# Gated attention: denominators inverted on 16 rows and spread by a product; output products of the first half among the gates of the second

## The chip, the cores and the metric

The kernel runs on one core of a Trainium2 chip. The metric is device microseconds of one execution. A core has five engines with an instruction stream each: TensorE (PE in the rows; its weight loads are PEld), VectorE (DVE), ScalarE (ACT), GpSimd (POOL) and SyncE (SP, which here only issues DMAs). They are ordered against each other by semaphores alone: an instruction adds to one when it is done, another engine waits for its value.

## The reference, cut to what matters

The whole program is six layers with a layer norm before and an addition behind each. The change lies in the fifth, a gated attention without softmax, over a context of 2048 rows (2 x 1024), with 1024 query rows of 512 features in 2 halves (one per batch):

```
q    = query @ Wq.T                          # 16 heads of 32
gate = sigmoid(query @ Wg.T + bg)
q, k = feature_map(q), feature_map(k)        # where(x > 0, x + 1, exp(x))
kv_summary = einsum('bhsd,bhse->bhde', k, v)
k_sum = k.sum(axis=-2)
z    = 1.0 / (einsum('bhld,bhd->bhl', q, k_sum)[..., None] + EPS)      # EPS 1e-6
attn = einsum('bhld,bhde->bhle', q, kv_summary) * z
out  = attn * gate @ Wo.T
```

The sixth layer is a feed-forward with block-wise 8-bit rounding: each block of 32 values is divided by its largest absolute value over 448, rounded, and multiplied back, for rows and for weights, ahead of each of three products (gate, up, down).

## The kernel before

Each layer is a function. `gated_cross_attention(c)` makes keys and values of the context. All that follows, from the query products of the fifth layer to the end of the program, is one block of `mx_feed_forward(c)`, so that both layers' work can be interleaved; each engine's order in it is written out by hand, and the line numbers of the rows are those of its calls.

Products that need full precision are made of float32r parts: a tensor is split into a high part (a copy on ScalarE) and a low part (raw minus high, on VectorE or GpSimd), and `product_of_parts` (lines 248 to 250) makes three passes, so that a tile of 128 x 512 over 512 features is 12 passes. Other products are plain float32, which the trace shows as two records each.

The work around the change, in the order of TensorE's stream:

- **Summaries.** Eight tiles of normed rows are turned, and kv and key sums are made in banks 0 to 3. VectorE masks them with `e.blocks` to block-diagonal 128 x 128 tiles: `e.kv` (L2859), and `e.ksum` (L2861), in which each of the 32 columns of a head holds the head's key sum.
- **Query products.** `JOBS` is eight pairs (n, m): half n of the tokens, chunk m of 128 features (4 heads). Job j is 12 passes into bank 4 + j % 2; ScalarE makes exp(min(x, 0)) in `e.ex`, VectorE the query result `e.qF` (L2866). Job j waits for the query result of j - 2. Behind job j stands `denominator(j - 1)` (L2961), one float32 product into bank j % 2. As `e.ksum` repeats a head's sum in 32 columns, the result has the denominator already spread over the 128 rows of the chunk. VectorE adds 1e-6 (`shift`, L2839) and takes reciprocals of 128 x 512 values (`inverse`, L2843): four between the query results (`INVERSES`), four among the gates (`LATE_INVERSES`).
- **Gates.** Job j is 12 passes into bank 6 + j % 2; behind it `numerator(j)` (L2968), a float32 product of `e.kv` and `e.qF` into bank 2 + j % 2, which waits for the gated product of j - 2. ScalarE makes the sigmoid in `e.gF` (L3072). VectorE turns one chunk of feed-forward weights (`turn_weights`, L2812), takes an inverse where one stands there, multiplies gate by inverse (`e.gz`, L2879) and then by the numerator (L2882). The turned weights are split: high part on ScalarE (`high_turned`), low part on GpSimd (`lows(range(W_FIRST))`, eight chunks).
- **Output products.** Eight tiles t of 128 tokens, four float32 products each (L3015), into bank 6 + t % 2, the banks of the gates. Tile t waits for the gated products of its half and, from t = 2, for the addition of tile t - 2; tile 0 also for the last gate. VectorE adds the tile to `c.x` (L2885), measures it (`measure_dve`, L135 to L139), GpSimd takes the root, and VectorE scales tile t - 1 to `c.xn` (`scale_by_blocks`, L150).
- **Rounding of the rows.** A unit is two tiles of `c.xn`. `unit_scales(u)` finds the block scales and divides (L2587 to L2620), `unit_round(u)` rounds and multiplies back (L2604 to L2620). Unit 0's scales come behind tile 2, its rounding behind the addition of tile 4. TensorE turns tiles 0 and 1 (`FIRST`, L2937) ahead of output tile 7, ScalarE copies them to high parts, VectorE makes the low parts (`low`, L2800), behind tile 5.
- **Feed-forward.** Steps s = 0 to 31 make a gate and an up product each (24 passes, `up`); from s = 8 a down product too. Step s waits for the low part of its turned tile. Ahead of steps 2, 4 and 6 TensorE turns the two tiles of the next unit. VectorE's scales and rounding of unit 1 + s/2 stand in steps 0, 2 and 4.

## Time and profile before

| | us |
|---|---|
| median of 3 runs | 1945.07 (1944.83 to 1945.47) |
| profiled execution | 1949.54 |
| its span, first to last instruction | 1947.8 |
| TensorE busy in the span | 1845.8 (95%) |
| VectorE busy | 1275.5 (65%) |
| ScalarE busy | 701.8 (36%) |
| GpSimd busy | 403.4 (21%) |
| mean granted clock of TensorE | 0.979 of 2.4 GHz |

The shares are means over six layers with different limits; what matters for the change is read from the stretch after 1548 us. An engine's record starts when it begins to work on an instruction; "[0.94 <-DVE e_gF L2882]" behind a record is the idle time of the engine before it and what ended it. The clock of a stretch is the share of full speed that was granted; it has two levels, 1.2 and 2.4 GHz, so that a mean between 0.5 and 1 is a mix of both.

### The profile page before, as it was taken

The page shows a single profiled execution, that of the slowest core. Times are in us where ns is not written, and L with a number is a line of the kernel's source. Part 1 is how long each engine was busy: PE and PEld are TensorE (multiplying, and loading weights), DVE is VectorE, ACT ScalarE, POOL GpSimd, SP SyncE. Part 2 cuts the span into 40 slices and gives each one's busy share as a digit, 9 for nine tenths or more (in the row PEclk, how much of TensorE's full clock was granted, in tenths as well). Part 3 has the DMA queues.
Part 4 walks back from the last instruction along what each step waited for, and adds up shares of the span by engine and source line. Part 5 has one row for each costly group of instructions (what it writes and reads, how often), then busy time and mean ns, then how long its engine had stood idle before and what let it go on. Part 6 is the DMA issues. An engine that isn't in the chain of part 4 may idle for free. (4 is left out here: it accounts for less than half of the span.)

```text
span 1947.8 us, 24670 instructions
## 1 busy us (share of the span) xinstructions
PE 1845.8 (95%) x9304; PEld 1384.6 (71%) x9304; DVE 1275.5 (65%) x2133; ACT 701.8 (36%) x1123; POOL 403.4 (21%) x306
## 2 busy tenths in 40 slices
PE   7999999899999999989999999999989999799998
PEld 5777886444443568758888888888878875678887
DVE  5334755665761666676787787687763398866766
ACT  3302232344445468733342342342334331212211
POOL 0000100211200258720121121111200011443532
PEclk9999998999999899999999999999999999899999
DMA  5102222232321311133122222313212100101101
GB/s 217 44 0 70 87 71 51 54 74 69 81 68 29 102 66 65 44 115 97 64 92 76 93 88 100 97 60 117 92 35 76 65 23 22 60 28 44 44 1 43
DMA packets 90374, 132.57 MB, mean 68 GB/s; under 512 B 11264, under 2 KB 54272, under 8 KB 88720
## 3 DMA queue, kind: packets, MB, share of 16 engines
q1 hardware_dynamic: 90256, 131.00, 21.4%
q8 instruction: 74, 1.21, 0.3%
q14 instruction: 44, 0.36, 0.1%
HBM read 97.21 MB, written 14.75 MB: 57 GB/s over the span
## 5 line engine op out<-in xcount | busy, mean ns | idle before, releaser
L802 DVE TENSOR_REDUCE b_nm<-ps 128x1 f32<-128x1024 f32 x128 | 153.1, 1219 | 91.1 <-PE ps L790 91.1
L1288 ACT ACTIVATE b_pr<-ps 128x512 f32<-128x512 f32 x256 | 133.5, 603 | 135.4 <-PE ps L1200 135.2
L248 PE MATMUL ps<-d_x_high,d_w_high 128*128 128x512 f32 x384 | 154.6, 403 | 1.7 <-issue 1.7
L249 PE MATMUL ps<-d_x_low,d_w_high 128*128 128x512 f32 x384 | 149.9, 390 | 0.0
L250 PE MATMUL ps<-d_x_high,d_w_low 128*128 128x512 f32 x384 | 149.9, 390 | 0.0
L2249 POOL TENSOR_TENSOR d_sqsum<-d_sqsum,d_sq 128x512 f32<-128x512 f32 x32 | 46.1, 1445 | 467.8 <-ACT d_sq L2161 467.5
L1212 PE MATMUL ps<-b_pr,b_VS 128*64 128x512 f32 x512 | 131.2, 636 | 0.0
L1745 POOL TENSOR_TENSOR c_h<-c_h,c_w_row 128x512 f32<-128x512 f32 x64 | 105.7, 1657 | 50.5 <-DMA c_w_row<-w_rows 27.8
L1200 PEld LDWEIGHTS ps<-b_qS,b_kS 98*128 98x128 f32 x256 | 44.1, 193 | 78.5 <-issue 52.3
L1200 PE MATMUL ps<-b_qS,b_kS 98*128 98x512 f32 x256 | 93.2, 447 | 6.9 <-ACT b_pr L1288 3.5
L790 PE MATMUL ps<-b_kS,b_qS 96*128 96x512 f32 x256 | 82.7, 408 | 5.9 <-DVE b_nm L802 4.5
L248 PEld LDWEIGHTS ps<-d_x_high,d_w_high 128*128 128x128 f32 x384 | 72.3, 188 | 17.3 <-issue 2.1
L250 PEld LDWEIGHTS ps<-d_x_high,d_w_low 128*128 128x128 f32 x384 | 72.2, 188 | 15.6
L249 PEld LDWEIGHTS ps<-d_x_low,d_w_high 128*128 128x128 f32 x384 | 72.4, 189 | 13.5
L1761 DVE TENSOR_TENSOR c_h<-ps,c_sq 128x512 f32<-128x512 f32 x64 | 44.3, 692 | 47.4 <-PE ps L250 25.3
L1212 PEld LDWEIGHTS ps<-b_pr,b_VS 128*64 128x64 f32 x512 | 32.3, 141 | 58.0 <-issue 51.1
L2361 DVE TENSOR_TENSOR d_y<-ps,d_y 128x512 f32<-128x512 f32 x56 | 38.7, 691 | 48.4 <-PE ps L250 48.4
L248 PE MATMUL ps<-f_gT_high,f_x_high 128*128 128x512 f32 x128 | 55.5, 434 | 14.0 <-issue 7.2
L2143 ACT ACTIVATE d_kF<-ps 128x512 f32<-128x512 f32 x32 | 19.1, 596 | 128.6 <-PE ps L250 128.6
L790 PEld LDWEIGHTS ps<-b_kS,b_qS 96*128 96x128 f32 x256 | 47.6, 194 | 20.5 <-DVE b_nm L802 10.9
L1096 POOL COPY b_VS<-b_V 128x256 f32<-128x256 f32 x32 | 12.0, 406 | 238.0 <-PE ps L1212 205.0
L3048 ACT ACTIVATE f_hF_high<-ps 128x512 fp32r<-128x512 f32 x32 | 19.0, 598 | 108.9 <-PE ps L2937 108.9
(441 smaller groups left out, 5027.8 us busy)
## 6 DMA issues: line engine op xcount, KB each, us to landing
b_kS<-b_k_parts SPq DMA_DIRECT2D x96, 128.0 KB, 2.3
f_rows<-d_fw SPq DMA_DIRECT2D x24, 512.0 KB, 2.8
f_w<-f_rows SPq DMA_DIRECT2D x12, 1024.0 KB, 4.8
c_w_row<-w_rows SPq DMA_DIRECT2D x16, 512.0 KB, 3.5
b_qS<-b_q_parts SPq DMA_DIRECT2D x96, 64.0 KB, 2.0
a_convT<-in_convT SPq DMA_DIRECT2D x4, 1024.0 KB, 13.1
d_w<-in_d_wq SPq DMA_DIRECT2D x16, 256.0 KB, 2.8
d_w<-in_d_wk SPq DMA_DIRECT2D x16, 256.0 KB, 3.0
```

Of the source, the lines that this page charges most:

```text
L248: nc.tensor.matmul(out, lhsT[0], rhs[0], start=start, stop=False)
L249: nc.tensor.matmul(out, lhsT[0], rhs[1], start=False, stop=False)
L250: return nc.tensor.matmul(out, lhsT[1], rhs[0], start=False, stop=stop)
L790: last = nc.tensor.matmul(c.ps[:, banks + n, :], qS[s_][0:96, h, t * P:(t + 1) * P], kS[s_][0:96, h, n * BANK:(n + 1) * BANK], start=True, ...
L802: nc.vector.tensor_reduce(nm[:, g % 2, u:u + 1], c.ps[:, banks:banks + 2, :], AX.XY, ALU.max, negate=True).then_inc(job_read, 1)
L1200: nc.tensor.matmul(c.ps[:, 4 + n % BANKS, :], kS[g % 2][0:98, h, k * P:(k + 1) * P], qS[g % 2][0:98, h, :], start=True, stop=True).then_in ...
L1212: last = nc.tensor.matmul(c.ps[2 * DH * hh:2 * DH * (hh + 1), 7, :], VS[:, 2 * (q % 2) + hh, k * VW:k * VW + VPAD], pr[:, (n + hh) % RING, :],
L1288: nc.scalar.activation(pr[:, n % RING, :], c.ps[:, 4 + n % BANKS, :], ACT.Exp).then_inc(exp_done, 1)
L1745: nc.gpsimd.tensor_tensor(h[j % HR][:], h[j % HR][:], head.w_row[e % 2][:, n * BANK:(n + 1) * BANK], ALU.mult).then_inc(hw_done, 1)
L1761: nc.vector.tensor_tensor(h[j % HR][:], c.ps[:, 2 + j % 2, :], sq[:, j % 2, :], ALU.mult).then_inc(h_done, 1)
L2249: nc.gpsimd.tensor_tensor(sqsum[:, tok], sqsum[:, tok], sq[:, b, :], ALU.add).then_inc(sqsum_done, 1)
L2361: nc.vector.tensor_tensor(y[:, t, :], c.ps[:, 2 + j % 2, :], y[:, t, :], ALU.add).then_inc(a_moved, 1)
```

## The change

The denominators are no longer made spread over 128 rows. `e.ksum` gets 16 columns, one per head (masked with the new constant `e.heads`), and the four chunks of a half are summed in one group of four float32 products, `denominators(b)`, into 16 rows of bank b: those of half 0 behind query product 4, those of half 1 behind gate 0. VectorE shifts and inverts 16 x 512 values per half. The inverse is split into a high part (ScalarE) and a low part (VectorE), and `spread_inverse(j)` spreads it to 128 rows by two float32r products with the 0/1 matrix `e.headsT`, into bank j % 2; VectorE multiplies the gate by the spread inverse straight from the bank.

Gates now go in pairs: two gate products, two spreads, two numerators. Behind the numerators of the third and fourth pair stand output tiles 0, 1 and 2, 3, into banks 4 and 5, which the query products have left; tiles 4 to 7 follow as before in banks 6 and 7. VectorE adds and measures tiles 0 and 1 ahead of the gated products of the last pair. The high part of the gate weights moves from the rows of `c.xn` that hold tiles 0 to 3 to those of tiles 4 to 7, since tile 0 is scaled while gates still run.

The eight first weight chunks are turned in two groups of four, and their low parts are made by VectorE (`low_turned`) and no longer by GpSimd. In the tail, the scales of unit 1 come behind tile 5, the low parts of the first turned tiles behind tile 6 (before: behind tile 5), and the scales of units 2 and 3 each one place earlier, behind the rounding of the unit before. SP issues two more loads, `e.heads` ahead of the output weights and `e.headsT_raw` ahead of the first weight rows.

```diff
...
-        self.ksum = c.at("e_ksum", [P, 2, KD, P], F32, 112)
+        self.ksum = c.at("e_ksum", [P, 2, KD, 16], F32, 112)
+        self.heads = c.at("e_heads", [P, KD, 16], F32, 112.5)
...
-        self.z = c.at("e_z", [P, 2 * KD, BANK], F32, 132)
+        self.z = c.at("e_z", [16, 2, BANK], F32, 132)
+        self.z_parts = [c.at("e_z_high", [16, 2, BANK], F32R, 136), c.at("e_z_low", [16, 2, BANK], F32R, 140)]
+        self.headsT_raw = c.at("e_headsT_raw", [16, KD, P], F32, 144)
+        self.headsT = c.at("e_headsT", [16, KD, P], F32R, 146)
...
-        self.wg_parts = [c.at("e_wg_high", [P, KD, DM], F32R, 32), c.at("e_wg_low", [P, KD, DM], F32R, 60)]
+        self.wg_parts = [c.at("e_wg_high", [P, KD, DM], F32R, 40), c.at("e_wg_low", [P, KD, DM], F32R, 60)]
...
+    def e_out_bank(t):
+        return c.ps[:, (4 if t < TT // 2 else 6) + t % 2, :]
...
+            sp.dma_start(e.heads[:], c.dram["e_heads"]).then_inc(in_heads, 16)
             sp.dma_start(e.woT[:], tiled(c.dram["e_woT"])).then_inc(in_wo, 16)
             sp.wait_ge(kv_done, 2)
+            sp.dma_start(e.headsT_raw[:], c.dram["e_headsT"]).then_inc(in_headsT, 16)
...
-            lows(range(W_FIRST))
...
-            def shift(j):
-                dve.wait_ge(den_done, j + 1)
-                nc.vector.tensor_scalar(e.z[:, j, :], c.ps[:, j % 2, :], 1e-6, None, ALU.add).then_inc(z_shifted, 1)
-
-            def inverse(j):
-                dve.wait_ge(z_shifted, j + 1)
-                nc.vector.reciprocal(e.z[:, j, :], e.z[:, j, :]).then_inc(z_ready, 1)
+            def inverse(b):
+                dve.wait_ge(den_done, b + 1)
+                nc.vector.tensor_scalar(e.z[:, b, :], c.ps[0:16, b, :], 1e-6, None, ALU.add).then_inc(z_shifted, 1)
+                dve.wait_ge(z_shifted, b + 1)
+                nc.vector.reciprocal(e.z[:, b, :], e.z[:, b, :]).then_inc(z_ready, 1)
+
+            def low_inverse(b):
+                dve.wait_ge(z_high, b + 1)
+                nc.vector.tensor_tensor(e.z_parts[1][:, b, :], e.z[:, b, :], e.z_parts[0][:, b, :].bitcast(F32),
+                                        ALU.subtract).then_inc(z_low, 1)
+
+            def gate_over_z(j):
+                b, m = JOBS[j]
+                dve.wait_ge(gate_ready, j + 1)
+                dve.wait_ge(spread_done, j + 1)
+                if j >= 2:
+                    dve.wait_ge(ag_done, j - 1)
+                nc.vector.tensor_tensor(e.gz[:, j % 2, :], c.ps[:, j % 2, :], e.gF[:, m, tokens(b)], ALU.mult).then_inc(gz_done, 1)
+
+            def low_turned(i):
+                high_, low_ = weight_parts(i)
+                dve.wait_ge(w_high_done, i + 1)
+                nc.vector.tensor_tensor(low_, turned_weights(i), high_.bitcast(F32), ALU.subtract).then_inc(w_low_done, 1)
+
+            def gated(j):
+                b, m = JOBS[j]
+                dve.wait_ge(gz_done, j + 1)
+                dve.wait_ge(num_done, j + 1)
+                nc.vector.tensor_tensor(e.gF[:, m, tokens(b)], c.ps[:, 2 + j % 2, :], e.gz[:, j % 2, :], ALU.mult).then_inc(ag_done, 1)
+
+            def add_gated(t):
+                dve.wait_ge(e_out_done, t + 1)
+                nc.vector.tensor_tensor(c.x[:, t, :], e_out_bank(t), c.x[:, t, :], ALU.add).then_inc(e_added, 1)
+
+            def measure(t):
+                dve.wait_ge(e_added, t + 1)
+                norm.measure_dve(dve, t)
+                if t >= 1:
+                    norm.scale_by_blocks(dve, t - 1)
...
-                    nc.vector.tensor_scalar(e.ksum[:, b, m, :], e.blocks[:], c.ps[:, 2 * b + m // 2, col + P:col + W],
+                    nc.vector.tensor_scalar(e.ksum[:, b, m, :], e.heads[:, m, :], c.ps[:, 2 * b + m // 2, col + P:col + W],
                                             None, ALU.mult).then_inc(kv_ready, 1)
...
-                if j >= 1:
-                    shift(j - 1)
-                    if j - 1 in INVERSES:
-                        inverse(INVERSES[j - 1])
-            shift(NJ - 1)
-            for j, (b, m) in enumerate(JOBS):
-                turn_weights([j])
-                if j in LATE_INVERSES:
-                    inverse(LATE_INVERSES[j])
-                dve.wait_ge(gate_ready, j + 1)
-                dve.wait_ge(z_ready, j + 1)
-                nc.vector.tensor_tensor(e.gz[:, j % 2, :], e.z[:, j, :], e.gF[:, m, tokens(b)], ALU.mult).then_inc(gz_done, 1)
-                dve.wait_ge(gz_done, j + 1)
-                dve.wait_ge(num_done, j + 1)
-                nc.vector.tensor_tensor(e.gF[:, m, tokens(b)], c.ps[:, 2 + j % 2, :], e.gz[:, j % 2, :], ALU.mult).then_inc(ag_done, 1)
-            for t in range(TT):
-                dve.wait_ge(e_out_done, t + 1)
-                nc.vector.tensor_tensor(c.x[:, t, :], c.ps[:, 6 + t % 2, :], c.x[:, t, :], ALU.add).then_inc(e_added, 1)
-                dve.wait_ge(e_added, t + 1)
+                if j == 4:
+                    inverse(0)
+                elif j == 5:
+                    low_inverse(0)
+            for i in range(NJ // 2):
+                units = range(KD * i, KD * (i + 1)) if i < 2 else []
+                turn_weights(units)
+                if i == 0:
+                    inverse(1)
+                    low_inverse(1)
+                elif i == 3:
+                    for t in range(2):
+                        add_gated(t)
+                        measure(t)
+                for j in (2 * i, 2 * i + 1):
+                    gate_over_z(j)
+                for j in (2 * i, 2 * i + 1):
+                    gated(j)
+                for u in units:
+                    low_turned(u)
+            for t in range(2, TT):
+                add_gated(t)
                 if t == 4:
...
-                norm.measure_dve(dve, t)
-                if t >= 1:
-                    norm.scale_by_blocks(dve, t - 1)
+                measure(t)
                 if t == 2:
                     unit_scales(0)
                 elif t == 5:
+                    unit_scales(1)
+                elif t == 6:
                     for r in FIRST:
                         low(r)
...
-                    unit_scales(1 + s // 2)
                     unit_round(1 + s // 2)
+                    if s < 4:
+                        unit_scales(2 + s // 2)
...
-            def denominator(j):
+            def denominators(b):
+                pe.wait_ge(q_ready, KD * (b + 1))
+                for m in range(KD):
+                    last = nc.tensor.matmul(c.ps[0:16, b, :], e.ksum[:, b, m, :], e.qF[:, m, tokens(b)],
+                                            start=m == 0, stop=m == KD - 1)
+                last.then_inc(den_done, 1)
+
+            def spread_inverse(j):
                 b, m = JOBS[j]
-                pe.wait_ge(q_ready, j + 1)
+                pe.wait_ge(z_low, b + 1)
                 if j >= 2:
-                    pe.wait_ge(z_shifted, j - 1)
-                nc.tensor.matmul(c.ps[:, j % 2, :], e.ksum[:, b, m, :], e.qF[:, m, tokens(b)],
-                                 start=True, stop=True).then_inc(den_done, 1)
+                    pe.wait_ge(gz_done, j - 1)
+                for part in range(2):
+                    last = nc.tensor.matmul(c.ps[:, j % 2, :], e.headsT[:, m, :], e.z_parts[part][:, b, :],
+                                            start=part == 0, stop=part == 1)
+                last.then_inc(spread_done, 1)
...
-                if j == 1:
+                if j == 4:
                     pe.wait_ge(kv_ready, 2 * NJ)
-                if j >= 1:
-                    denominator(j - 1)
-            for j, (n, m) in enumerate(JOBS):
+                    denominators(0)
+
+            def gate(j):
+                n, m = JOBS[j]
                 if j >= 2:
                     pe.wait_ge(gate_ready, j - 1)
-                pe.wait_ge(w_low, 2)
                 for k in range(KD):
                     last = product_of_parts(nc, c.ps[:, 6 + j % 2, :], [w_[:, k, m * P:(m + 1) * P] for w_ in e.wg_parts],
                                             [x[:, k, tokens(n)] for x in e.x_parts], k == 0, k == KD - 1)
                 last.then_inc(gate_done, 1)
-                if j == 0:
-                    denominator(NJ - 1)
-                numerator(j)
-            for t in range(TT):
+
+            def project(t):
                 pe.wait_ge(ag_done, KD * (1 + t // 4))
-                if t == 0:
-                    pe.wait_ge(gate_ready, NJ)
+                if t >= 2:
+                    pe.wait_ge(e_added, t - 1)
+                for k in range(KD):
+                    last = nc.tensor.matmul(e_out_bank(t), e.gF[:, k, t * P:(t + 1) * P], e.woT[:, k, :],
+                                            start=k == 0, stop=k == KD - 1)
+                last.then_inc(e_out_done, 1)
+
+            pe.wait_ge(w_low, 2)
+            for i in range(NJ // 2):
+                gate(2 * i)
+                if i == 0:
+                    denominators(1)
+                gate(2 * i + 1)
+                if i == 0:
+                    pe.wait_ge(headsT_ready, 1)
+                    pe.wait_ge(z_shifted, 2)
+                for j in (2 * i, 2 * i + 1):
+                    spread_inverse(j)
+                for j in (2 * i, 2 * i + 1):
+                    numerator(j)
+                if i == 2:
+                    pe.wait_ge(q_ready, NJ)
                     pe.wait_ge(in_wo, 16)
+                if i >= 2:
+                    for t in (2 * i - 4, 2 * i - 3):
+                        project(t)
+            pe.wait_ge(gate_ready, NJ)
+            for t in range(4, TT):
                 if t == TT - 1:
                     for r in FIRST:
                         turn(r)
-                if t >= 2:
-                    pe.wait_ge(e_added, t - 1)
-                for k in range(KD):
-                    last = nc.tensor.matmul(c.ps[:, 6 + t % 2, :], e.gF[:, k, t * P:(t + 1) * P], e.woT[:, k, :],
-                                            start=k == 0, stop=k == KD - 1)
-                last.then_inc(e_out_done, 1)
+                project(t)
+            pe.wait_ge(ag_done, NJ)
...
+            def high_inverse(b):
+                act.wait_ge(z_ready, b + 1)
+                nc.scalar.activation(e.z_parts[0][:, b, :], e.z[:, b, :], ACT.Copy).then_inc(z_high, 1)
...
+                if j == 5:
+                    high_inverse(0)
+                    act.wait_ge(in_headsT, 16)
+                    nc.scalar.activation(e.headsT[:], e.headsT_raw[:], ACT.Copy).then_inc(headsT_ready, 1)
             for j, (n, m) in enumerate(JOBS):
                 act.wait_ge(gate_done, j + 1)
                 nc.scalar.activation(e.gF[:, m, tokens(n)], c.ps[:, 6 + j % 2, :], ACT.Sigmoid,
                                      bias=e.bg[:, m:m + 1]).then_inc(gate_ready, 1)
-                high_turned(j)
+                if j == 1:
+                    high_inverse(1)
+                if j in (1, 3):
+                    for i in range(2 * j - 2, 2 * j + 2):
+                        high_turned(i)
...
```

## Rows read from the trace of the kernel before

**Rows 1.** Stretches: start:end, length, busy (instructions) of PE, PEld, DVE, ACT, POOL, clock, DMA

```profile
1548.27:1637.57 89.30, 86.76 (x300) 54.84 (x298) 76.69 (x105) 24.59 (x37) 14.71 (x14) 1.00 0.13 48
1652.71:1666.64 13.93, 13.93 (x49) 11.15 (x49) 9.21 (x18) 1.20 (x2) 0.00 (x0) 0.78 0.00 1
1668.65:1679.67 11.02, 11.02 (x49) 9.07 (x50) 10.79 (x24) 1.20 (x2) 0.04 (x1) 1.00 0.00 0
1685.52:1698.44 12.92, 12.92 (x49) 10.46 (x49) 12.92 (x21) 3.05 (x5) 9.82 (x8) 0.84 0.23 83
1713.62:1915.00 201.38, 201.38 (x933) 166.58 (x932) 138.37 (x266) 44.45 (x74) 80.37 (x51) 1.00 0.08 27
```

**Rows 2.** What TensorE waited for, 1548 to 1714 us: total, times, longest

```profile
PE ps L248 <- issue: 7.2, 1, 7.2
PE ps L248 <- DVE f_x_low L2800: 6.8, 3, 4.8
PE ps L2968 <- DVE e_gF L2882: 0.9, 1, 0.9
PE ps L3015 <- DVE e_gF L2882: 0.8, 1, 0.8
```

**Rows 3.** VectorE's busy time in the gate stage (start:end, length, busy, clock, DMA)

```profile
1582.10:1612.18 30.08, 28.05 (x30) 1.00 0.17 57
```

**Rows 4.** Order of time: start, length, instruction; query products (PE), a query result (DVE)

```profile
1551.11 0.39 PE L248 MATMUL ps<-e_x_high,e_wq_high 128*128 128x512 f32 x1
...
1553.84 1.02 PE L2961 MATMUL ps<-e_qF,e_ksum 128*128 128x512 f32 x2
...
1557.46 1.02 PE L2961 MATMUL ps<-e_qF,e_ksum 128*128 128x512 f32 x2
...
1555.32 0.69 DVE L2866 SCALAR_TENSOR_TENSOR e_qF<-ps,e_ex 128x512 f32<-128x512 f32 x1 [2.03 <-ACT e_ex L3069]
```

**Rows 5.** Order of time, TensorE: output products and the first gate product behind

```profile
1608.47 24.27 PE L3015 MATMUL ps<-e_woT,e_gF 128*128 128x512 f32 x56 [0.78 <-DVE e_gF L2882]
...
1634.43 3.70 PE L3015 MATMUL ps<-e_woT,e_gF 128*128 128x512 f32 x8 [0.82 <-DVE x L2885]
...
1637.57 0.79 PE L248 MATMUL ps<-f_gT_high,f_x_high 128*128 128x512 f32 x1
```

**Rows 6.** Groups by line and shape, VectorE: busy us, mean ns, idle before

```profile
L2843 DVE RECIPROCAL e_z<-e_z 128x512 f32<-128x512 f32 x8 | 26.6, 3327 | 0.0
...
L2839 DVE TENSOR_SCALAR e_z<-ps 128x512 f32<-128x512 f32 x8 | 5.4, 673 | 0.0
```

**Rows 7.** Few rows or columns: groups of VectorE; order of time of TensorE

```profile
L1073 DVE MEMSET b_kS<- 2x4096 f32 x1 | 3.5, 3472 | 0.9 <-issue 0.9
...
L2253 DVE MEMSET d_S<- 128x768 f32 x1 | 0.7, 698 | 2.9 <-PEq L3106 2.9
...
684.26 1.04 PE L1532 MATMUL ps<-ident,c_w 128*16 128x128 f32 x8
```

**Rows 8.** Order of time, VectorE: the tail of the norm

```profile
1619.04 0.69 DVE L2885 TENSOR_TENSOR x<-ps,x 128x512 f32<-128x512 f32 x1 [1.16 <-PE ps L3015]
...
1621.35 1.28 DVE L2587 TENSOR_REDUCE f_scale<-xn 128x16 f32<-128x512 f32 x2
...
1624.31 0.68 DVE L2885 TENSOR_TENSOR x<-ps,x 128x512 f32<-128x512 f32 x1
...
1627.21 0.76 DVE L2604 TENSOR_SCALAR f_aux<-xn 128x512 uint32<-128x512 uint32 x2
...
1632.23 0.69 DVE L135 BATCH_NORM_STATS2 stats<-x 128x6 f32<-128x512 f32 x1
...
1635.88 1.28 DVE L2800 TENSOR_TENSOR f_x_low<-ps,f_x_high 128x512 fp32r<-128x512 f32 x2
```

**Rows 9.** Order of time, TensorE: turn of tiles 2 and 3, the product behind

```profile
1650.64 1.09 PE L2937 MATMUL ps<-ident,xn 128*128 128x128 f32 x8 [1.59 <-DVE xn L2620]
...
1652.71 0.80 PE L248 MATMUL ps<-f_gT_high,f_x_high 128*128 128x512 f32 x1 [0.98 <-DVE f_x_low L2800]
```

8 lines of the change are left out of this document (5 added, 3 removed).

## The prediction, made before the changed kernel ran

> **What bounds the kernel now.** I read the busy time and the clock by stretch first, for the stretch from the query products (1548.27 us) to the end; then what TensorE waited for in it; then the order of time of TensorE and of VectorE.
>
> From 1713.62 to 1915.00 us TensorE is busy in every microsecond at the full clock [rows 1], and nothing of that work is touched. So the end is set by the moment at which that dense part begins, and the whole question is how late TensorE is when it gets there. Ahead of it, from 1548.27 to 1637.57 us, it is busy for 86.76 of 89.30 us at clock 1.00 [rows 1]. Its waits there are three, of 0.9 and 0.8 us for the gated product or the gate [rows 2] and of 0.8 ahead of the last output tile [rows 5]. The larger losses lie behind 1637.57 us: 1.6 us for the turn of the third quantised tile [rows 9], 6.8 us in three waits for the low parts of turned tiles (the longest 4.8) and 7.2 us, put down to issue, ahead of the ninth pair of gate and up products [rows 2]; and twice the clock falls to its lower level of 1.2 GHz for a while, seen as a mean of 0.78 and 0.84 [rows 1].
>
> VectorE looks like the busier engine in the gate stage: 28.05 of 30.08 us [rows 3], thanks to the reciprocals, 8 of 3.33 us [rows 6]. But TensorE hardly waits for it there.
>
> **What the change does to TensorE's work.** A product of 12 float32r passes takes 1553.84 - 1551.11 = 2.73 us; with one float32 denominator product behind it the pitch is 1557.46 - 1553.84 = 3.62 us, so that one costs 0.89 [rows 4]. Float32 products in a row cost less: 56 records in 24.27 us, two to a product, 0.86 each, and four make an output tile of 3.44 us [rows 5].
>
> Denominators: eight products become eight products, in two groups of four, 3 x 0.86 + 0.89 = 3.47 us each. That their result has 16 rows gives nothing: eight products with 128x16 weights take 1.04 us [rows 7], eight with 128x128 weights 1.09 [rows 9]. The other end, if cost followed the 16 columns, would be 6.94 x 16/128 = 0.9 us for both, a gain of 6.0; no row supports it.
>
> Spread of the inverses: new, 16 float32r products over 16 rows with 512 columns. The nearest row is a float32r pass of the gates, 2.73/12 = 0.23 us [rows 4]: 3.6 us in all, on TensorE's path. Bounds: nothing (a gain of 3.6 against my sum) and the float32 rate, 16 x 0.86 = 13.8 (10.1 more). I take 3.6, since both operands are typed as those of the gate products are.
>
> Walk along TensorE, in us. Query products 0 to 4 end at 1551.11 + 4 x 2.73 = 1562.0; denominators 1565.5; products 5 to 7 1573.7; gate 0 1576.4; denominators 1579.9; gate 1 1582.6; spreads 0 and 1 (4 x 0.23) and two numerators (0.86 + 0.89) 1585.3. Three more rounds of two gates, two spreads and two numerators are 8.1 each, 24.4, and output tiles 0 and 1 lie between them, 6.9: 1616.5. Output tile 2 ends at 1620.0. Before, the first output tile began at 1608.47 [rows 5], so the third ended at 1608.47 + 3 x 3.44 = 1618.8. **TensorE is 1.2 us later here**, though the waits of 0.9 and 0.8 are gone.
>
> **No wait takes their place up to there.** VectorE's query result of product 1 is done at 1555.32 + 0.69 = 1556.0, 2.2 us after the product [rows 4], and product j needs that of j-2, 2.73 us earlier. The first inverse (shift 0.67 and reciprocal 3.33 [rows 6]) begins with the denominators done, 1565.6, and is over at 1569.6; query result 5 can't begin before 1568.2 + 1.5 = 1569.7, so it isn't held up. The second group of denominators starts 2.7 us after the last query product, behind gate 0: margin 0.5 us. The second inverse is done near 1584.3 and its low part near 1585.6; the spreads of the second half need it at 1599. A reciprocal over 16 rows costs what it costs over 128: a fill of 2 rows takes 3.47 us for 4096 elements a row, one of 128 rows 0.70 for 768 [rows 7], 0.8 to 0.9 ns an element either way. If it were cheaper, nothing would move.
>
> **Edits off the path.** Six reciprocals (6 x 3.33 = 20.0 us) and six shifts (4.0) leave VectorE; eight low parts of the first weights come to it from GpSimd, at 0.64, as the low parts of turned tiles (1.28 for two [rows 8]), 5.1 us, with two small low parts, 1.3. That is 17.6 us less on VectorE, in a stage where TensorE asks for 36 us and VectorE now has some 26. GpSimd then only has the roots of the norm in this stage. ScalarE's three small copies lie between query results and gates. The two small loads go ahead of the output weights and the first weight rows in SP's queue, which are used over 25 us later. Cover for all of these is the gate products; without it the second inverse, 4.0 us, would be on the path once.
>
> **The tail of the norm, on the path.** VectorE adds output tile 2 right behind the tile, 0.24 us, so at 1620.2 (before 1619.04 [rows 8]). From here it does not rest, and the changed order counts. Lengths by the starts in [rows 8]: add, measure and scale of tile 2 2.31; scales of unit 0 2.96; tile 3 and the add of tile 4 2.90; rounding of unit 0 5.02; measure of tile 4 and tile 5 3.65. Before, the low part of the first turned tile came here. Now the scales of unit 1 (2.96) and tile 6 (2.31) come ahead of it: 1620.2 + 16.84 + 5.27 = 1642.3 instead of 1635.88. The first gate product of the feed-forward follows 0.75 us later (a low part of 0.64, and a start), **at 1643.1 instead of 1637.57**. TensorE has ended its last output tile at 1637.57 + 1.2 = 1638.8, since that waits for the add of tile 5 as before: it stands for about 4 us.
>
> **What of these 5.5 us comes back.** Products 0 and 1 take 11.02 at the full clock, as products 4 and 5 did [rows 1]. After a pause of 4 us the clock is down at first. Two pairs of products with such a fall took 12.92 (after a wait of 4.8) and 13.93 (after waits of 1.6 and 1.0 around the turns) [rows 1, 2, 9]: 1.90 or 2.91 more. I take 1.90, my pause being unbroken like the longer one. So products 1 end at 1656.0. The rounding of unit 1 ends near 1651.9 (low parts 1.3, tile 7 2.3, its scale 1.0 with the wait for GpSimd, rounding 5.0, all behind 1642.3), so the turn of tile 2 no longer waits (1.6 saved). From this turn to the products was 1652.71 - 1650.64 = 2.07 [rows 9]: products 2 at 1658.1, with VectorE free at 1656.7 for their low part at 1657.3. Ahead of them TensorE stands only as long as it did ahead of products 4, where the clock held, so 11.02 instead of 13.93: 1669.1. Turn and wait 2.01, products 4 and 5 11.02: **1682.1 instead of 1679.67, 2.4 us late**. From here order and queues are those of before (the wait of 4.8 runs from product 5's end through VectorE, the 7.2 behind it through VectorE and GpSimd), and the 2.4 us reach the end.
>
> By the Trainium skill (TensorE: Matmul & The Clock Gate, "Part 4: PE-mode transpose") transposes do not count as activity as products do. By that rule the pause ahead of products 2 of before is one of 3.66 us, nearer to mine than the other, the price is 2.91, and the sum is 3.4 us late, 1948.5. The row of before agrees so far that the clock fell there although eight turns stood in the middle; which price a pause of 4 us has, no row shows.
>
> **Sum:** the profiled execution took 1949.54 us, span 1947.8 and 1.7 around it; it becomes 1952.0. The median of the runs shown, 1945.07, lies 4.5 below the profiled one; the same difference is put on it: **1947.5 us**, 0.13% more. This kernel's measurement tells about 0.2%, 3.9 us, from no change.
>
> **Rivals.**
> 1. The clock falls again ahead of products 2, because the turn and its wait come 13 us after the first fall: 2.91 more, as that pair once paid. 2.4 + 2.9 = 5.3 late, 1950.4: slower. For it: the turn of before fell there with pauses of only 1.6 and 1.0. Against it: ahead of products 4, same turn and a wait of 1.0, it held. It decides where the pause, turn included, gets longer than the 2.0 that held, and at the latest at the 3.7 that fell; I expect 2.1, and each late step of VectorE there lengthens it.
> 2. VectorE, not TensorE, sets the pace of the gate stage, and its 17.6 us come off. Then the two waits of 1.7 and the hole ahead of the first output tile vanish and VectorE's tail starts up to 13 us sooner (four late reciprocals): 1932. For it: 28.05 busy of 30.08. Against it: TensorE's 86.76 of 89.30. A smaller form has spreads and 16-row denominators both at the low end of their bounds, 9.6 less than forecast: 1937.9.
> 3. The spreads run at the float32 rate: 10.1 more in front of the tail, 1957.6.
> 4. The order of the tail is no loss, because the clock holds at 1643.1: then VectorE's products of the first two steps set products 2, at 1656.8, and 1.1 us remain: 1946.2, no change.
>
> **How the numbers follow.** Forecast, with the fall at either price, 0.55, and rival 4 0.12: no change, 0.67. Slower: rival 1 0.16, rival 3 0.03, and small waits that I count as covered, 0.06: 0.25. Faster, rival 2: 0.08. The range reaches from the spreads at nothing, 1943.9, rounded to 1943.5, to rival 1 with both falls at the higher price (3.4 + 2.9 = 6.3) and 1.1 us for a lost margin, 1952.5.
>
> **What would show it.** In the changed profile: output tile 2 near 72 us behind the first query product, without a wait of TensorE from there back; the first product of the feed-forward near 95 us behind it, with a wait of about 4 us for the low part; no wait for the turn of tile 2; the clock down in products 0 and 1 and full in 2 and 3. I am wrong if TensorE waits among the gates, if the spreads are not 0.23 us each, if the tail reaches the low part before 1641 us, or if the waits of 4.8 and 7.2 us change.

## The result and the profile after

The changed kernel takes 1948.04 us in the median (1944.96 to 1953.92, 20 runs), the kernel before, run beside it, 1944.96 (1937.95 to 1946.16, 20 runs): a ratio of 1.0022, 95% interval 1.0014 to 1.0030. That is 3.1 us by the medians and 4.3 by the ratio, on either side of the 3.9 us that I had called no change. The forecast was 1947.5 us with 2.4 us of loss.

The profiled execution of after took 1947.78 us (span 1946.0), less than that of before (1949.54, span 1947.8). This is no gain. The first query product came at 1542.97 us of the span, before at 1548.27 [rows 4], with the same products ahead of it; in the fourteen traces of this study it came anywhere from 1540.98 to 1548.63. So all that follows is counted from the first query product, written as +us. From there to the end before took 1947.8 - 1548.27 = 399.53 us, after 1946.0 - 1542.97 = **403.03, 3.50 more**.

TensorE after, in order of time (start, length, line, operation, count, and in brackets the idle time ahead and what ended it):

```profile
1556.47 0.39 PE L250 MATMUL ps<-e_x_high,e_wq_low 128*128 128x512 f32 x1
1556.79 3.61 PE L3005 MATMUL ps<-e_qF,e_ksum 128*16 128x512 f32 x8
1560.33 0.50 PE L248 MATMUL ps<-e_x_high,e_wq_high 128*128 128x512 f32 x1
1560.66 0.40 PE L249 MATMUL ps<-e_x_low,e_wq_high 128*128 128x512 f32 x1
...
1577.59 0.39 PE L250 MATMUL ps<-e_x_high,e_wg_low 128*128 128x512 f32 x1
1577.91 0.49 PE L3015 MATMUL ps<-e_z_high,e_headsT 16*128 16x512 f32 x1
1578.25 0.39 PE L3015 MATMUL ps<-e_z_low,e_headsT 16*128 16x512 f32 x1
1578.48 0.39 PE L3015 MATMUL ps<-e_z_high,e_headsT 16*128 16x512 f32 x1
1578.71 0.39 PE L3015 MATMUL ps<-e_z_low,e_headsT 16*128 16x512 f32 x1
1579.04 1.98 PE L3023 MATMUL ps<-e_qF,e_kv 128*128 128x512 f32 x4
1580.46 0.79 PE L248 MATMUL ps<-e_x_high,e_wg_high 128*128 128x512 f32 x1
1581.09 0.39 PE L249 MATMUL ps<-e_x_low,e_wg_high 128*128 128x512 f32 x1
...
1613.24 17.33 PE L3062 MATMUL ps<-e_woT,e_gF 128*128 128x512 f32 x40
...
1632.24 3.67 PE L3062 MATMUL ps<-e_woT,e_gF 128*128 128x512 f32 x8 [0.79 <-DVE x L2878]
1639.51 0.47 PE L248 MATMUL ps<-f_gT_high,f_x_high 128*128 128x512 f32 x1 [3.60 <-issue]
...
1652.11 1.04 PE L2983 MATMUL ps<-ident,xn 128*128 128x128 f32 x8
1654.12 0.50 PE L248 MATMUL ps<-f_gT_high,f_x_high 128*128 128x512 f32 x1 [0.97 <-DVE f_x_low L2809]
...
1678.14 1.04 PE L2983 MATMUL ps<-ident,xn 128*128 128x128 f32 x8
1684.00 0.50 PE L248 MATMUL ps<-f_gT_high,f_x_high 128*128 128x512 f32 x1 [4.82 <-DVE f_x_low L2809]
```

Two things to see. The new products stand in the stream without a bracket: TensorE waits for nobody among the gates, where before it waited 0.9 and 0.8 us [rows 2]. And a new hole of 3.60 us stands ahead of the first feed-forward product, which came at 1639.51 (+96.54); before it came at +89.30 without a wait [rows 1]. The trace puts the hole down to issue; VectorE's order names what was late:

```profile
1561.15 3.34 DVE L2850 RECIPROCAL e_z<-e_z 16x512 f32<-16x512 f32 x1
...
1616.88 0.69 DVE L2878 TENSOR_TENSOR x<-ps,x 128x512 f32<-128x512 f32 x1 [2.67 <-PE ps L3062]
...
1638.72 1.28 DVE L2809 TENSOR_TENSOR f_x_low<-ps,f_x_high 128x512 fp32r<-128x512 f32 x2
```

The low part starts at 1638.72 and the product 0.79 us later, as 0.75 had been reckoned. Between the addition of tile 2 (1616.88, for which VectorE waited) and this low part no VectorE record has an idle bracket. The stretches after (length, busy time of PE, PEld, DVE, ACT, POOL with instructions, granted clock, DMA share, GB/s), namely the first 88 us from the query products, products 0 and 1, products 2 and 3, products 6 and 7, and the dense rest:

```profile
1542.97:1630.97 88.00, 88.00 (x305) 53.85 (x304) 55.91 (x95) 23.34 (x37) 2.88 (x4) 1.00 0.13 49
1639.51:1652.11 12.60, 12.60 (x49) 10.21 (x50) 11.61 (x24) 1.20 (x2) 0.77 (x1) 0.86 0.00 0
1654.12:1665.11 10.99, 10.99 (x48) 9.07 (x49) 9.03 (x18) 1.20 (x2) 0.00 (x0) 1.00 0.01 2
1684.00:1696.60 12.60, 12.60 (x48) 10.21 (x49) 12.60 (x19) 3.05 (x5) 9.50 (x8) 0.86 0.22 75
1711.00:1912.00 201.00, 201.00 (x932) 166.24 (x931) 137.23 (x261) 44.45 (x74) 80.82 (x52) 1.00 0.08 27
```

TensorE is now busy in every microsecond of the first 88, VectorE for 55.91 of them. The clock's fall has moved: before it lay on products 2 and 3 (13.93 us at 0.78 [rows 1]), now on products 0 and 1 (12.60 at 0.86), behind the hole, and 2 and 3 take 10.99 at the full clock. The dense rest is as dense as before. TensorE's waits from the query products to 1715 us (total, times, longest):

```profile
PE ps L248 <- DVE f_hF_low L2809: 7.3, 1, 7.3
PE ps L248 <- DVE f_x_low L2809: 6.8, 3, 4.8
PE ps L248 <- issue: 3.6, 1, 3.6
PE ps L3062 <- DVE x L2878: 0.8, 1, 0.8
```

The waits of 4.8 and 7.2 (now 7.3) have stayed. Behind the second of them the clock is down as well, in before as in after, which I had not seen; the first products behind it, before and after, at the lower level:

```profile
1706.26:1710.11 3.85, 3.85 (x9) 3.08 (x10) 3.85 (x6) 0.00 (x0) 1.95 (x1) 0.50 0.02 4
...
1704.54:1708.28 3.74, 3.74 (x9) 2.97 (x10) 3.74 (x6) 0.00 (x0) 1.95 (x1) 0.50 0.00 0
```

Against before, in us:

| place | before | after | later by |
|---|---|---|---|
| last output tile starts | +86.16 | +89.27 | 3.11 |
| first feed-forward product | +89.30 | +96.54 | 7.24 |
| turn of the third tile | +102.37 | +109.14 | 6.77 |
| turn of the fifth tile | +118.37 | +122.14 | 3.77 |
| turn of the seventh tile | +131.40 | +135.17 | 3.77 |
| end | +399.53 | +403.03 | 3.50 |

### The profile page after: what moved, and what is told of

The parts are those of the page before. It is cut to its first block and busy times, and to the rows that moved or that the text cites. A ratio compares the mean times of both kernels' runs of the same rounds, so it can differ in the third digit from the quotient of the medians.

```text
span 1946.0 us, 24689 instructions
## 1 busy us (share of the span) xinstructions
PE 1843.6 (95%) x9316; PEld 1381.8 (71%) x9320; DVE 1259.0 (65%) x2131; ACT 702.9 (36%) x1126; POOL 392.5 (20%) x298
```

## The experiments

Two measures stand beside each run: the ratio of its times to runs of the kernel before on the same chip, and from its one trace the time from the first query product to the end ("to the end"). The two agree only within some 3 us, since the stretch ahead of the query products differs from execution to execution; a difference of two such traces is read at the place where it arises.

**The two halves of the change, alone.** The first run keeps the new gates and puts the tail's order back (the lines marked + are those taken from before):

```diff
-                    unit_scales(1)
-                elif t == 6:
...
+                    unit_scales(1 + s // 2)
                     unit_round(1 + s // 2)
-                    if s < 4:
-                        unit_scales(2 + s // 2)
```

> The changed kernel with the tail in the order of before: scales of unit 1 back into step 0 of the feed-forward, low parts of the first turned tiles back behind output tile 5. Measure: time from the first query product to the last instruction, 399.5 us in the profile of before, 403.0 in the changed one. Theory A (the loss is TensorE's added work among the gates: tile 2 is added 3.1 us later than before, and VectorE's tail then runs as before): everything is 3.1 us later than before, 402.6, so undoing the order gives back only 0.4; the hole of 3.6 us ahead of the first feed-forward product is gone, but the turn of tile 2 waits 1.6 us again and the clock falls there again (2.9). Theory B (the order of the tail is the loss, through that hole and the fall of the clock behind it, 3.6 + 1.6): 397.8 to 398.5, faster than before.

Measured: ratio 1.0005 (0.9994 to 1.0015), 399.36 to the end. The third tile's turn and products 2 and 3 in its trace:

```profile
1648.33 1.09 PE L2980 MATMUL ps<-ident,xn 128*128 128x128 f32 x8 [1.55 <-DVE xn L2624]
...
1650.40:1661.43 11.03, 11.03 (x49) 9.07 (x50) 9.12 (x18) 1.20 (x2) 0.00 (x0) 1.00 0.01 1
```

The turn comes at 1648.33 - 1542.94 = +105.39, 3.02 later than before's 102.37, and the hole is gone. Yet the lateness doesn't reach the end: products 2 and 3 keep the full clock behind the same pause of 1.55 us, and 2.9 us come back. Neither theory had that.

The second run is the kernel before with the same edit the other way round.

> The kernel before with nothing but the tail of the changed one: scales of unit 1 behind output tile 5, low parts of the first turned tiles behind tile 6. Theory A: the first feed-forward product comes 4.3 us later (VectorE reaches the low part 5.3 later, of which 1.0 was slack), a fall of the clock of 1.6 us moves there, and the wait for the turn of tile 2 (1.6) and the fall behind it (2.9) go: 0.5 to 1.0 later than before, 400.0 to 400.5. Theory B: the hole is a loss of its own, 4.3 + 1.6, 405.4, and the time is up by 0.3%.

Measured: ratio 1.0001 (0.9990 to 1.0012), 399.90 to the end: theory A, whose 400.0 it misses by 0.1. The new order alone makes the hole and the fall behind it:

```profile
1639.96 0.64 PE L248 MATMUL ps<-f_gT_high,f_x_high 128*128 128x512 f32 x1 [3.62 <-DVE f_x_low L2800]
...
1639.96:1652.56 12.60, 12.60 (x48) 10.20 (x49) 11.65 (x24) 1.20 (x2) 0.78 (x1) 0.86 0.00 0
```

It pays 4.2 us (the first product at +93.46 in place of 89.30) and 1.6 for the fall, and gets back the wait for the turn and the 2.9 us of the fall that before had at products 2 and 3. At the seventh tile's turn the new gates alone cost 0.1 us (+131.51 for +131.40), the new tail alone 0.7 (+132.12), **both together 3.8**. That is 0.1 + 0.7 + 2.9 = 3.7: each alone is paid for by sparing the same fall of 2.9 us, which can be spared once only.

**Is VectorE the bound among the gates?** The kernel before without its eight reciprocals, which is more relief than the change gives (8 x 3.33 = 26.6 us against 17.6):

```diff
             def inverse(j):
-                dve.wait_ge(z_shifted, j + 1)
-                nc.vector.reciprocal(e.z[:, j, :], e.z[:, j, :]).then_inc(z_ready, 1)
+                pass
...
-                dve.wait_ge(z_ready, j + 1)
+                dve.wait_ge(z_shifted, j + 1)
```

> The kernel before without its eight reciprocals (the shifted denominators are multiplied in, not inverted): 26.6 us less for VectorE in the query and gate stages and nothing else changed. Theory A (TensorE sets the pace there): only its waits of 0.9 and 0.8 us go, so 1.3 to 1.7 less, 398.0. Theory C (VectorE sets the pace of the gates): the four late reciprocals come off, 13 us less, 386.

Measured: ratio 0.9972 (0.9962 to 0.9981), 395.19 to the end. Among the gates it brings the waits and no more, as theory A has it; behind them the fall at products 2 and 3 is missing here too, 2.9 us, which is why the end lies below that theory's 398.0:

```profile
1605.10 24.27 PE L3014 MATMUL ps<-e_woT,e_gF 128*128 128x512 f32 x56
...
1546.91:1605.10 58.19, 58.19 (x228) 41.99 (x226) 28.88 (x48) 21.37 (x34) 9.09 (x7) 1.00 0.16 57
1649.35:1660.38 11.03, 11.03 (x49) 9.08 (x50) 9.12 (x18) 1.20 (x2) 0.00 (x0) 1.00 0.01 1
```

The first output tile begins at +58.19, before at +60.20 [rows 5]: 2.0 us earlier, not the 13 of the rival. TensorE sets the pace there.

**What a spread costs.** The changed kernel with the high part of the inverse spread alone, eight products less:

```diff
-                for part in range(2):
-                    last = nc.tensor.matmul(c.ps[:, j % 2, :], e.headsT[:, m, :], e.z_parts[part][:, b, :],
-                                            start=part == 0, stop=part == 1)
-                last.then_inc(spread_done, 1)
+                nc.tensor.matmul(c.ps[:, j % 2, :], e.headsT[:, m, :], e.z_parts[0][:, b, :],
+                                 start=True, stop=True).then_inc(spread_done, 1)
```

> The changed kernel with the spread of the high parts alone, one product per chunk and not two; the low part of the inverses is made but not multiplied, so the inverses are rounded. Theory A (work among the gates comes out one to one): four spreads took 1.13 us in the changed profile, two should take 0.6 to 0.7, so 4 x 0.45 = 1.8 to 2.1 less, 401.0. Theory C (VectorE's queue sets the gates, spreads are free): no change, 403.0.

Measured: ratio 1.0003 (0.9992 to 1.0013), 402.72 to the end. The first feed-forward product comes at +94.72, 1.82 earlier than in the changed kernel: 1.82/8 = 0.23 us for a product, as forecast, and one for one through the tail. Behind the hole, still 3.60, the fall cost more: products 0 and 1 took 13.59 in place of 12.60, so that most of the gain is gone again: 0.3 us are left at the end, where theory A had 2.

**Is the fall at products 2 and 3 fixed by the order of the work?** The kernel before once more, for its trace.

> The kernel before once more, for its trace alone. Theory A (whether the clock falls at products 2 and 3 of the feed-forward layer, behind pauses of 1.6 and 1.0 us around the turns, is not fixed by the order of the work: it fell in the trace of before and held in two relatives of it with the same pauses): products 2 and 3 take either 13.9 or 11.0 us, and from the first query product to the end it is 399.5 or 396.6 us; with 11.0 that is shown. Theory B (the order fixes it): 13.9 and 399.5 again.

Measured: 399.32 to the end, and

```profile
1647.65 1.09 PE L2937 MATMUL ps<-ident,xn 128*128 128x128 f32 x8 [1.63 <-DVE xn L2620]
...
1649.72:1663.60 13.88, 13.88 (x48) 11.15 (x49) 9.21 (x18) 1.20 (x2) 0.00 (x0) 0.78 0.00 1
```

The fall is there again, theory B. So in the kernel before it isn't a matter of the execution; and of before and after, each traced twice, every fall at products 0 to 7 repeats within 0.05 us. But the pause ahead of it doesn't decide alone either: with the turn at a wait of 1.55 to 1.63 and the product at a wait of 0.98, three traces fell (before, this one, and a relative below) and two held (new gates with the old tail, and no reciprocals), these with one trace each. Two things set the groups apart in the traces. Those that fell have the waits of 0.9 and 0.8 us among the gates, some 42 to 44 us earlier, and those that held have none. And the pause comes at another moment: the turn at +102.37, 102.37 and 102.38 in those that fell, at +105.39 and +100.37 in those that held. No run changed either alone, so these are differences that were seen and not a cause that was shown.

**Does the hole make the fall of products 0 and 1?** The changed kernel with work put into the hole:

```diff
+            pe.wait_ge(w_low_done, KD * 2)
+            for i in range(14):
+                nc.tensor.matmul(c.ps[:, 2, :], gT[0][:, 0, i % KD, 0:P], gT[0][:, 0, i % KD, :], start=True, stop=True)
             for s in range(STEPS + LAG):
```

> The changed kernel with 14 float32r products of the feed-forward layer's first weights, whose result nobody reads, in the hole of 3.6 us ahead of the first product of that layer: 14 x 0.23 = 3.2 us. Theory A (the 1.6 us that products 0 and 1 take longer are the clock's fall, and the pause makes the fall): the first product of the layer stays at 96.5 us from the first query product, products 0 and 1 take 11.0 in place of 12.6, and from the first query product to the end 401.4 us (403.0). Theory B (the slow start has another cause, a first use of these weights or of the banks): 12.6 and 403.0 again.

Measured: ratio 1.0029 (1.0017 to 1.0041), 402.40 to the end.

```profile
1633.37 3.78 PE L3094 MATMUL ps<-f_gT_high 128*128 128x512 f32 x14
1637.49 0.50 PE L248 MATMUL ps<-f_gT_high,f_x_high 128*128 128x512 f32 x1 [0.34 <-DVE f_x_low L2809]
...
1637.49:1648.51 11.02, 11.02 (x49) 9.07 (x49) 10.41 (x23) 1.20 (x2) 0.77 (x1) 1.00 0.00 0
1680.88:1694.13 13.25, 13.25 (x48) 10.69 (x49) 13.25 (x21) 3.04 (x5) 10.15 (x8) 0.82 0.26 97
```

The pause makes that fall: without it products 0 and 1 take 11.02. The filling reads the same weights, so that it would also take away the cost of a first use (theory B); but the kernel before has that first use without a hole, and at the full clock (the first of its passes follows a float32 product and lasts longer):

```profile
1637.57:1648.90 11.33, 11.33 (x50) 8.99 (x48) 10.62 (x26) 1.20 (x2) 1.55 (x2) 1.00 0.00 0
```

The 1.6 us don't stay: products 2 wait 0.5 longer for VectorE, which now sets them, and products 6 and 7, behind their unchanged wait, take 13.25 in place of 12.60. 0.6 us are left at the end (theory A had 1.6), and no gain that the times can tell.

**The changed kernel again**, beside the runs that follow.

> The changed kernel again, on the chip of the three runs above, as their measure. Theory A (the loss is the 3.5 us from the first query product to the end that the profiles show, 403.0 against 399.5): ratio to the kernel before 1.0015 to 1.0025, and 403 us from the first query product to the end. Theory B (the 3 us between the medians are scatter of chips and of the part ahead of the gates): a ratio of 0.9995 to 1.001.

Measured: 1949.83 us, ratio 1.0023 (1.0010 to 1.0035), 403.17 to the end. Theory A; the loss is real, and the ratio agrees with the first comparison.

**The tail moved forward with the gates.** All four output tiles of the first half stand behind the numerators of the third pair (jobs 4 and 5), and their additions and measures ahead of the last pair's gated products. The edit also puts the rounding of unit 0 ahead of tile 4's addition, and the low parts of the first turned tiles back behind tile 5, where before has them; the scales of unit 1 stay ahead of them (two places of the edit):

```diff
-                if i >= 2:
-                    for t in (2 * i - 4, 2 * i - 3):
+                if i == 2:
+                    for t in range(TT // 2):
                         project(t)
...
+                if i == 2:
+                    for t in range(TT // 2):
+                        add_gated(t)
+                        measure(t)
+                        if t == 2:
+                            unit_scales(0)
+            unit_round(0)
+            for t in range(TT // 2, TT):
```

> The changed kernel with the output tiles one step further forward: all four tiles of the first half of the tokens behind the numerators of heads 4 and 5 on TensorE, their additions and maxima on VectorE ahead of the rounding of the second half, so that after the gates only two narrow products and the fifth tile's scales stand ahead of the first product of the feed-forward layer. Theory A (the hole of 3.6 us in the changed kernel is the lateness of the two tiles' maxima and turns; it carries a fall of the clock of 1.6 us with it): from the first query product, the first product of the feed-forward layer at 92 us (96.5 in the changed kernel, 89.3 before), no fall of the clock in products 0 and 1, the turn of the third tile without a wait, from the first query product to the end 397 to 398.5 us (403.0 changed, 399.5 before): some 5 us less than the changed kernel, 1 to 2.5 us less than before. Theory B (VectorE's order is tight, its earlier adds only push the gated products back and with them the numerators): a wait of 2 us or more among the gates, and 401 us or more in all.

Measured: 1945.65 us, ratio 1.0012 (1.0001 to 1.0022), 399.03 to the end. Against the changed kernel beside it this is 4.2 us less by the medians and 4.1 by the traces: the hole and its fall are gone, and products 2 and 3 keep the full clock too (11.00). Products 0 and 1, which end at the turn at +103.80:

```profile
1636.36:1647.67 11.31, 11.31 (x50) 9.13 (x49) 10.67 (x25) 1.20 (x2) 1.55 (x2) 1.00 0.00 0
```

How much of this the early tiles bring, and how much the low parts' place, no run separates. Against the kernel before it isn't the gain that theory A had (397 to 398.5): from +136.82 on it stands where before stood (+137.25), in the same waits of 4.82 and then 7.51 us.

**Those two waits.** They are the same in before and after. In the feed-forward layer VectorE turns twelve chunks of weights in steps 5 to 7, and the scales of the second unit of h stand in step 5, ahead of the seventh tile's low part. The kernel before with that alone spread out:

```diff
-            j, count = t - 3, KD
+            return {1: list(range(8, 12)), 3: list(range(12, 16)), 5: list(range(16, 20))}.get(t, [])
...
-        if s == 5:
-            return [], [], fresh
+        if s < TT:
+            return [], fresh, []
...
-    SCALED_AT = {4: [0], 5: [1], 6: [2]} | {2 * u + 1: [u] for u in range(3, STEPS // 2)}
+    SCALED_AT = {4: [0], 6: [1, 2]} | {2 * u + 1: [u] for u in range(3, STEPS // 2)}
```

> The kernel before with nothing but the edit of the feed-forward layer: turned weights spread over steps 1, 3 and 5, scales of the second h-unit one step later. Theory A (both waits are made by the order of that layer): from the first query product to the end 389 to 394 us (399.5 before), so some 6 to 10 us less than the kernel before. Theory B (VectorE's load): no change over 2 us. Where this gains what the run with both edits gains over the run with the early tiles, the change of the gates and the two waits have nothing to do with each other.

Measured: 1937.06 us, ratio 0.9959 (0.9944 to 0.9974), 389.62 to the end. The same edit on the kernel with the early tiles:

> The kernel before this one in the list, and in the feed-forward layer the turned weights of output columns of steps 5 to 7 spread over steps 1, 3 and 5, ahead of the h product of the step, and the scales of the second h-unit one step later. Theory A (the waits of 4.8 and 7.2 us, the same in the kernel before and the changed one, are made by the order of the feed-forward layer alone: VectorE comes to the seventh tile's low part late because scales and rounding stand ahead of it, and TensorE to the first product of the up projection late): the wait of 4.8 shrinks to some 1 us and the fall of the clock behind it (1.6 to 1.9 us) goes, the wait of 7.2 shrinks to under 2; from the first query product to the end 385 to 391 us (399.5 before, 403.0 changed), 1934 to 1938 us in all. Theory B (the waits are VectorE's load in this stage, wherever they are taken): they come back under other names, 396 us or more.

Measured: 1936.47 us, ratio 0.9963 (0.9950 to 0.9975), 389.27. Both gain about what theory A had, and the wait of 7.2 us is gone in both. But the early tiles add nothing to it here, and new waits have come ahead of products 2: 3.78 us in the one, 5.16 in the other, each with a fall of 1.5 to 1.6, since the turns of step 1 stand ahead of the third tile's low part on VectorE. So the turns were put into steps 2, 4 and 6 (the same line with those three numbers), on the kernel before and on the one with the early tiles, side by side.

> The kernel before with the turned weights of the feed-forward layer spread over steps 2, 4 and 6 in place of 1, 3 and 5 (the scales of the second h-unit one step later as there): in the odd steps they lay ahead of the third tile's low part on VectorE, 2.5 us, and TensorE waited 3.8 us for it and the clock fell (12.6 us for products 2 and 3 in place of 11.0). Theory A (only the place of these turns made that wait): the wait shrinks to 1.0 to 1.6 us, products 2 and 3 take 11.0, and from the first query product to the end 385 to 387 us (389.6 with the odd steps, 399.5 before). Theory B (VectorE has some 13.0 us of work in each pair of steps of 13.1 us, and the third h-unit's scales now meet the last turns): the waits come back at the seventh tile or at the ninth pair of products, 388 to 392 us.

Measured: 1934.89 us, ratio 0.9959 (0.9943 to 0.9974), 389.35 to the end: theory B. Its wait ahead of products 2 is 0.98 again, but the fall of before is back, and the seventh tile still waits:

```profile
1679.18 0.80 PE L248 MATMUL ps<-f_gT_high,f_x_high 128*128 128x512 f32 x1 [3.33 <-DVE f_x_low L2799]
...
1647.90:1661.81 13.91, 13.91 (x48) 11.15 (x49) 11.48 (x22) 3.50 (x6) 3.93 (x4) 0.78 0.13 39
1679.18:1692.81 13.63, 13.62 (x49) 11.04 (x50) 11.97 (x22) 3.49 (x6) 9.29 (x7) 0.79 0.22 78
```

> The changed kernel with four tiles early and the turned weights spread over steps 2, 4 and 6 in place of 1, 3 and 5. Theory A (as in the same edit of the kernel before: the wait of 5.2 us ahead of products 2 was the turned weights' place): it shrinks to 1 to 2 us, products 2 and 3 take 11.0, from the first query product to the end 383 to 386 us (389.3 with the odd steps). Theory B (VectorE's load in each pair of steps): 388 us or more.

Measured: **1930.71 us, ratio 0.9938 (0.9923 to 0.9953)**, 385.74 to the end, theory A and the best of all:

```profile
1649.59 0.50 PE L248 MATMUL ps<-f_gT_high,f_x_high 128*128 128x512 f32 x1 [2.09 <-DVE f_x_low L2808]
...
1676.19 0.50 PE L248 MATMUL ps<-f_gT_high,f_x_high 128*128 128x512 f32 x1 [1.08 <-DVE f_x_low L2808]
...
1649.59:1660.60 11.01, 11.01 (x49) 9.07 (x50) 10.94 (x22) 2.46 (x5) 1.15 (x1) 1.00 0.01 2
1542.66:1725.00 182.34, 176.04 (x703) 124.63 (x702) 143.78 (x265) 48.45 (x79) 43.37 (x33) 1.00 0.13 47
```

No wait is longer than 2.1 us, and from the first query product to 1725 us the clock doesn't fall (the last line). Against the run beside it, which has the old gates, this is 4.2 us less by the medians and 3.6 by the traces. With the weights in the odd steps the same pair differed by 0.6 and 0.35 us. So with the weights in the even steps the new gates and the edit of the tiles together are worth some 4 us: the old gates still pay a wait of 3.3 us and two falls, the others neither. That the work taken off VectorE is what brings this is argued and not shown, since no run has the new gates and this order of the weights without the early tiles.

## Why the prediction came out as it did

The time (1948.04 for 1947.5) and the mechanism came out; the loss is larger than forecast, 3.1 to 4.3 us for 2.4, and so came to lie on the bound between no change and slower. The 0.5 us between forecast and median are less than these times can tell apart. Step by step:

- **No waits among the gates, VectorE's 17.6 us off the path.** Right: no bracket there, and without all reciprocals TensorE gains 2.0 us up to the output tiles, nearly all of it the two waits. VectorE's busy time went down by 16.5 us (1275.5 to 1259.0). The 16-row reciprocal took 3.34 us, as the 128-row one [rows 6].
- **TensorE's walk.** This is the term that was mis-sized. Tile 2 was added at +73.91, forecast 1620.2 - 1548.27 = +71.93: 2.0 late. By the rows of after a group of denominators takes TensorE from 1556.70 (0.23 behind the last pass) to 1560.33, 3.63, and the pass that follows lasts 0.33 in place of 0.23: 3.73 for 3.47, twice, 0.52. Four spreads take from 1577.82 to 1579.04, 1.22 for 0.92, four times, 1.2. Two numerators take 1.42 and a following first pass of 0.63 in place of 0.23: 1.82 for 1.75, four times, 0.28. Together 2.0. The spread itself was right, 0.23 each, as the run with eight fewer shows; what the sum left out is the change from one kind of product to another, 0.1 us or more at each here, which the single float32 product of before at 0.89 us [rows 4] had hardly shown. The bounds covered it; the value didn't.
- **VectorE's tail, without rest from the addition of tile 2 to the low part.** Right: forecast 22.1 us, measured 1638.72 - 1616.88 = 21.84. The first product came 1.7 us later than forecast (+96.54 for +94.83), which is the walk's error less the 0.3 by which the tail was shorter; the hole was 3.60 for "about 4".
- **The fall in products 0 and 1.** Right in place, 1.58 us for 1.90. The higher price of 2.91, with which the sum came to 3.4 us, didn't come; that 3.50 us were measured in the end is chance, since what they have over 2.4 comes from the walk.
- **No wait for the turn of the third tile, no fall in products 2 and 3.** Both right. The reason that I gave for the second, that TensorE stands only as long as ahead of products 4, agrees with every trace: behind a turn that doesn't wait and a wait of 0.97 to 2.09 us, 23 places in the fourteen traces (products 2, 4 and 6), the products took 10.99 to 11.08. What doesn't carry is the other half, that the pauses of before make the fall: they held in two other kernels and fell in three traces. The rule that I cited on that fall (the Trainium skill, TensorE: Matmul & The Clock Gate, "Part 4: PE-mode transpose": turns don't count as activity as products do) doesn't decide it either: turns and waits were the same in both groups.
- **The waits of 4.8 and 7.2 unchanged.** Right: 4.82 and 7.33. They were beyond the change, and worth more than it. But the clock falls three times in before and not twice, as I wrote: also behind the wait of 7.2. That fall is the same in both (3.85 and 3.74 us of products at the lower level) and leaves the sum as it was.
- **The sum.** 2.4 at the seventh tile's turn was forecast, 3.77 measured: + 1.7 for the walk, - 0.3 for the fall. At the end 3.50: the fall behind the wait of 4.82 cost 0.3 less than before (12.60 us for 12.92 [rows 1]).

Of the rivals, the one on VectorE as the bound fell with the run without reciprocals, the spreads at the float32 rate with the rows of after. A second fall ahead of products 2 didn't come. The fourth, no fall at the first product, was seen where the hole was filled: VectorE then set products 2, as that rival had it, at +110.01 (forecast for it 108.5, and 1.7 for the walk).

The forecast took the 2.9 us of before's fall as a gift of the new tail. The runs of the halves show it better: whichever half is changed, that fall goes, and the other half then costs its full price.

## What to carry to other kernels

The work taken off VectorE, which isn't the bound, brought nothing by itself: the new gates cost 3 to 4 us with the tail that they came with, and are 4 us ahead of the old ones where four tiles were moved forward with them and the weights out of the way. In a walk along a busy TensorE, put a price on each change from one kind of product to another and not only on the products. Where a pause carries a fall of the clock, ask which fall two edits have in common, since neither's gain can then be added to the other's; and look first at the longest waits of the stretch, even if the change at hand doesn't touch them.

## What the runs showed of the hardware

Behind each of the 18 waits of 3.1 us or more ahead of products 0 to 7, in the fourteen traces, the clock was down for a while; behind none of the 23 places with a turn that didn't wait and then a wait of up to 2.09 us. But the price of a fall isn't set by the length of the pause ahead of it. Behind a hole of 3.6 us two pairs of products took 12.60 (after, and the new tail alone) and 13.59 us, behind the unchanged wait of 4.8 us 12.60 to 13.45 (the last without reciprocals, +132.35 to +145.80), behind waits of 1.6 and 1.0 around turns either 13.9 or 11.0, and at the full clock they take 11.0. The parts of three such pairs that ran at the lower level (products 2 and 3 of before, 0 and 1 of after and of the run with one spread):

```profile
1652.71:1658.91 6.20, 6.20 (x15) 4.84 (x16) 6.13 (x15) 0.60 (x1) 0.00 (x0) 0.50 0.00 0
...
1640.01:1643.42 3.41, 3.41 (x9) 2.67 (x8) 2.87 (x7) 0.00 (x0) 0.77 (x1) 0.50 0.00 0
...
1638.80:1644.36 5.56, 5.56 (x13) 4.40 (x14) 5.02 (x13) 0.06 (x1) 0.78 (x1) 0.50 0.00 0
```

The loss is a little under half of that time: 2.91 of 6.20, 1.58 of 3.41 and 2.57 of 5.56 us. In after the clock stood at 1.00 through the hole of 3.6 us and went down only at 1640.01, 0.5 us behind the start of the products; in the run with one spread, whose hole is as long and comes 1.8 us earlier, it was down 1.3 us ahead of them (from 1637.53). So behind pauses of the same length the clock went down at different moments, and with that the price differed. Filling one pause made a later fall dearer by 0.65 us. Something beside the length of the pause enters into it, the work ahead of it or the moment at which it comes; which of them is open.

The same products ahead of the changed stretch took from 1541.0 to 1548.6 us in different executions. Most of that arises in the first 700 us: the turn that stands at 684.26 in before [rows 7] stood at 677.50 in the trace whose query products came at 1540.98, 6.8 of the 7.3 us between the two. What makes it was not followed up; it is why a single trace's span says nothing of a change of 3 us, and why places within the stretch were compared.
